# Alternating the matmuls of two products in a block-pipelined transformer layer on TensorE

## What was changed

In the steps from block 2 to block 14 the first product of a chunk and the tile of the second product are no longer one after the other: behind each 512-column matmul into `ps_h` come two 256-column matmuls into `ps_o`. The waits of the tile now stand before the chunk's first matmul, and the waits on `s_glo` before the first use of each chunk of the block before. The transposes of block `i + 1` move from within chunk 1 to the end of chunk 0. Step 1 and the last step stay as they were.

```diff
--- before.py
+++ after.py
@@ -689,9 +689,42 @@
                 if t % 2 == 1 or (last and t == 2):
                     ins.then_inc(s_o, 1)
 
+            def both_products(i, q, f, c, fprev, t):
+
+
+                r = 1 - q
+                pe.wait_ge(s_glo, HC * i + (c + 1 - HC))
+                if t % 2 == 0:
+                    pe.wait_ge(s_gated, 2 * (i - 1) + (t // 2 - 1))
+                terms = [(w, n, k) for n in (n_hi[q], n_lo[q]) for k in range(KD) for w in (w1_hi[f], w1_lo[f])
+                         if n is n_hi[q] or w is w1_hi[f]]
+                pairs = [(g, w, j) for j in range(HC)
+                         for g, w in ((g_hi[r], w2_hi[fprev]), (g_hi[r], w2_lo[fprev]), (g_lo[r], w2_hi[fprev]))]
+                for m, (w, n, k) in enumerate(terms):
+                    if c == 0 and w is w1_hi[f]:
+
+                        pe.wait_ge(s_nhi if n is n_hi[q] else s_nlo, KD * i + (k + 1))
+                    last_h = nc.tensor.matmul(ps_h[:, c, :], w[:, k, c * P:(c + 1) * P], n[:, k, :],
+                                              start=(m == 0), stop=(m == len(terms) - 1))
+                    if m == len(terms) - 1:
+                        last_h.then_inc(s_h, 1)
+                    for u in (2 * m, 2 * m + 1):
+                        g, v, j = pairs[u]
+                        if t == 0 and u % 3 == 0:
+                            pe.wait_ge(s_glo, HC * (i - 1) + (j + 1))
+                        last_o = nc.tensor.matmul(ps_o[:, t, :], g[:, j, t * P:(t + 1) * P], v[:, j, :],
+                                                  start=(u == 0), stop=(u == len(pairs) - 1))
+                if t % 2 == 1:
+                    last_o.then_inc(s_o, 1)
+
             def step(i, q, f, fprev, second=False, last=False):
 
-
+                if not second and not last:
+                    for c in range(HC):
+                        both_products(i, q, f, c, fprev, c)
+                        if c == 0:
+                            transposes(i + 1)
+                    return
                 tiles_after = ((0,), (1,), (), (2, 3)) if last else ((0,), (1,), (2,), (3,))
                 for c in range(HC):
                     first_product(i, q, f, c)
```

## What the kernel has to compute

```python
emb = silu(t) @ ada_w + ada_b
shift, scale, gate_msa = split(emb, 3, axis=1)
norm = layernorm(x) * (1.0 + scale[:, None]) + shift[:, None]
norm = where(m, norm, 0.0)
fwd = gelu_exact(norm @ ssm_w1 + ssm_b1) @ ssm_w2 + ssm_b2
bwd = flip(gelu_exact(flip(norm) @ bwd_w1 + bwd_b1) @ bwd_w2 + bwd_b2)
x = x + gate_msa[:, None] * where(m, fwd + bwd, 0.0)
ff_ada = silu(t) @ ffada_w + ffada_b
shift_mlp, scale_mlp, gate_mlp = split(ff_ada, 3, axis=1)
ff_norm = layernorm(x) * (1.0 + scale_mlp[:, None]) + shift_mlp[:, None]
ff_out = gelu_tanh(ff_norm @ ff_w1 + ff_b1) @ ff_w2 + ff_b2
return x + gate_mlp[:, None] * ff_out
```

## Baseline

| what | value |
|---|---|
| time, median of 3 runs | 219.68 us (219.6 to 220.82) |
| span of the profiled execution (its own time is not recorded apart from the three above) | 218.3 us |
| TensorE busy | 209.3 us (96%) |
| VectorE, ScalarE, GpSimd busy | 173.8, 133.6, 114.6 us |
| granted TensorE clock | full speed in all stretches from 20 to 210 us |
| chain that ended last: second product (L687), first product (L668), transposes (L655) | 40%, 36%, 6% of the span |
| GELU (L366), g_hi (L369), one half of n_hi (L361) | mean 655, 598, 600 ns |
| g_lo (L464), scaling of norm (L452), shift (L256) | mean 687, 1781, 2406 ns |
| TensorE's wait for g_lo at L687, in all | 0.4 us |

### Its profile

How to read it: one execution, slowest core, us unless ns; L and a number is a source line. 1 busy time by engine, 2 the same in 40 slices (tenths; PEclk the granted TensorE clock), 3 DMA queues, 4 the chain that set the end, 5 groups by cost and what they waited for, 6 DMA issues and landing times.

```text
span 218.3 us, 3691 instructions
## 1 busy us (share of the span) xinstructions
PE 209.3 (96%) x1325; PEld 183.9 (84%) x1325; DVE 173.8 (80%) x362; ACT 133.6 (61%) x233; POOL 114.6 (52%) x82
## 2 busy tenths in 40 slices
PE   7859999999999999999999999999999999999994
PEld 2437688799899989899989999899999999899993
DVE  3499995998979797899999798877888787554745
ACT  3357857485756749496497758494857667444600
POOL 1296663747264562947755553646474654424420
PEclk9999999999999999999999999999999999999999
DMA  5999680000000000000000000020202001020205
GB/s 178 277 374 354 196 275 22 0 3 2 0 0 3 0 2 2 0 0 0 3 0 0 0 3 0 2 101 0 96 0 96 0 17 80 0 96 0 96 3 192
DMA packets 7421, 13.48 MB, mean 62 GB/s; under 512 B 1136, under 2 KB 4592, under 8 KB 7408
## 3 DMA queue, kind: packets, MB, share of 16 engines
q1 hardware_dynamic: 7408, 13.31, 17.7%
HBM read 9.12 MB, written 4.19 MB: 61 GB/s over the span
## 4 chain that ended last, share of the span: by engine, by line
PE 83%; DVE 7%; DMA 3%; ACT 2%; POOL 2%; issue 1%; SPq 1%; DVEq 0%; POOLq 0%
PE ps_o L687 40%; PE ps_h L668 36%; PE ps_n L655 6%; DMA adab<-ada_b 3%; DVE g_lo L464 1%; DVE norm L452 1%; DVE n_lo L459 1%; ACT xhat L354 1%; POOL norm L271 1%; ACT n_hi L361 1%; DVE xhat L505 1%; POOL norm L275 1%; PE ps_n L687 1%; DVE stats L433 1%; DVE nmr L446 0%
## 5 line engine op out<-in xcount | busy, mean ns | idle before, releaser
L366 ACT ACTIVATE ps_h<-ps_h,b1s 128x512 f32<-128x512 f32 x64 | 42.0, 655 | 59.5 <-PE ps_h L668 59.3
L687 PE MATMUL ps_o<-w_hi,g_hi 128*128 128x256 f32 x252 | 72.3, 287 | 0.4 <-DVE g_lo L464 0.4
L687 PE MATMUL ps_o<-w_hi,g_lo 128*128 128x256 f32 x252 | 71.3, 283 | 0.0
L687 PE MATMUL ps_o<-w_lo,g_hi 128*128 128x256 f32 x252 | 71.3, 283 | 0.0
L250 POOL TENSOR_TENSOR gated<-gated,gateb 128x512 f32<-128x512 f32 x30 | 38.8, 1294 | 53.9 <-DVE gated L471 53.6
L464 DVE TENSOR_TENSOR g_lo<-ps_h,g_hi 128x512 fp32r<-128x512 f32 x64 | 43.8, 687 | 23.1 <-ACT g_hi L369 23.0
L668 PE MATMUL ps_h<-n_hi,w_hi 128*128 128x512 f32 x128 | 50.5, 394 | 0.6 <-ACT n_hi L361 0.6
L668 PE MATMUL ps_h<-n_hi,w_lo 128*128 128x512 f32 x128 | 50.7, 396 | 0.0
L687 PEld LDWEIGHTS ps_o<-w_hi,g_hi 128*128 128x128 f32 x252 | 48.1, 191 | 2.9 <-DVE g_lo L464 1.0
L687 PEld LDWEIGHTS ps_o<-w_lo,g_hi 128*128 128x128 f32 x252 | 48.2, 191 | 1.6
L687 PEld LDWEIGHTS ps_o<-w_hi,g_lo 128*128 128x128 f32 x252 | 48.1, 191 | 0.0
(11 more groups left out here) (57 smaller groups left out, 175.6 us busy)
## 6 DMA issues: line engine op xcount, KB each, us to landing
X<-x SPq DMA_DIRECT2D x7, 512.0 KB, 7.5
y<-X SPq DMA_DIRECT2D x7, 512.0 KB, 2.6
w<-ff_w SPq DMA_DIRECT2D x4, 256.0 KB, 6.3
adaw<-ada_w SPq DMA_DIRECT2D x3, 256.0 KB, 5.9
X<-x SPq DMA_DIRECT2D x2, 256.0 KB, 2.9
w<-ssm_w SPq DMA_DIRECT2D x2, 256.0 KB, 8.1
w<-bwd_w SPq DMA_DIRECT2D x2, 256.0 KB, 8.1
adaw<-ffada_w SPq DMA_DIRECT2D x1, 512.0 KB, 7.8
```

What stands on the lines that cost most here:

```text
L366: nc.scalar.activation(ps_h[:, c, :], ps_h[:, c, :], func, bias=b1s[:, f * HC + c:f * HC + c + 1]).then_inc(s_gelu, 1)
L687: ins = nc.tensor.matmul(dst, g[:, c, t * P:(t + 1) * P], w[:, c, :], start=(c == 0 and n == 0), stop=(c == HC - 1 and n == 2))
```

## Forecast, written ahead of the run

The prediction took the loop from transposes through chunk 1 and the other engines to the next transposes as the bound. To 219.7 us it added 8 (5 ordinary waits, 3 splitting and table): about 227.5 us, range 220.5 to 233.5.

## Measured

The edit cost 3.3% of the run time.

The changed kernel takes 227.01 us (226.53 to 228.73) against 220.01 us (219.6 to 220.82) before, a ratio of 1.033 with a 95% interval of 1.0293 to 1.0366. The span of the profiled execution went from 218.3 to 225.0 us, and TensorE's clock was granted in full in the stretch of the changed steps.

What follows compares the result with a forecast made beforehand.

Steps and rivals of the forecast that it cites:

- the loop becomes the bound: Chunk 1's end through GELU, norm and shift to the next transposes: needs 9.2 us, only about 8.8 of 12.16 left.
- The size of the ordinary wait: TensorE waiting at the transposes of each of twelve blocks: about 0.4 to 0.5 us each, 5 us together.
- The 3 us more for weight splitting and the activation table: Extra TensorE waiting in the blocks with weight splitting and the new activation table: about 3 us in all.
- alternating leaves TensorE's own sum as it is: Seams between 512- and 256-column matmuls: nothing lost or hidden there, so alternating should not change TensorE's total work time.
- The rival by which each matmul would become 5 to 8% faster: Alternating banks speed TensorE's matmuls and VectorE's freer order shortens the loop: near 214 us; faster by over 1%, chance 0.07.
- the shorter time for the last g_lo costs nothing: Last g_lo before its first reader in the second product: about 0.3 us less slack, counted as no cost.

## Review

### Why the kernel got slower, and how far the prediction held

**The main cause.** Between one block's transposes and the next runs a closed loop through all engines: transposes, the first product's chunk 1 (the second of its four parts), its GELU and the copies g_hi and n_hi on ScalarE, the normalised rows xhat on ScalarE, the scaling of norm on VectorE, the shift on GpSimd, transposes. The change lengthened it in two ways at once: the transposes were moved ahead of chunk 1, and the alternation put ten 256-column matmuls, 1.2 us, into chunk 1 before it is done. The loop then needs 12.68 us, TensorE's own work 12.09, and the difference is a wait at the transposes of each ordinary block. With the alternation kept and the transposes put behind chunk 1 the kernel took 219.12 us; with the transposes moved alone it took 220.77 us; with both, 227.01 us; with neither, 220.1. Neither part alone costs anything that the measurement can tell.

One link of this loop is not a matter of data. In one block of the changed kernel the transposes, which fill ps_n, run from 67.50 to 68.59; n_hi reads nothing but ps_n, yet it begins at 72.42: ScalarE's code has it behind the GELU of chunk 1, and ScalarE stands idle for 2.98 us ahead of that GELU. VectorE likewise makes nmr, which xhat needs, behind the g_lo of chunk 1, and it begins only at 73.17. No run changed these two orders, so what that would give is not known.

**That the loop becomes the bound: held.** The prediction said that some 8.8 us of a 12.16 us period were left for the way from the end of chunk 1 to the shift, and that this way takes 9.2 us. Measured in the changed kernel, it is 3.54 us from the transposes to the end of chunk 1 (said: 3.4) and 9.14 us from there to the next transposes, together 12.68. Taking 0.74 us out of the loop at the scaling alone, by moving GpSimd's addition of the bias behind the shift, brought most ordinary periods down to 12.08 to 12.17 us and the time to 221.67 us.

**The size of the ordinary wait: held, a little small.** Said were 0.4 to 0.5 us in each of twelve blocks, 5 us; ten ordinary periods grew by 0.50 us on average, which is a wait of some 0.57 us less the 0.07 us that TensorE's own work became shorter.

**The 3 us more for weight splitting and the activation table: failed.** The sum put 3 us on top for the blocks in which ScalarE splits weights and loads the new activation table, and only 1.1 us of it, one split, was read from the trace. This term was mis-sized. The two periods with splitting are 12.92 and 12.85 us long, together some 0.45 us over ordinary ones, and the one with the table load is 12.61 us, nothing over. The step left out that the scaling, when it comes later, no longer runs beside GpSimd's bias and is 0.74 us shorter, which gives back most of the 1.1 us of the split.

That the sum of about 227.5 us (its terms, 219.7 + 8, make 227.7) came so close to 227.01 is in part luck. The twelve periods grew by 6.4 us and not by 8: these 3 us were too much by some 2.5, the 5 us for the ordinary wait too little by some 0.9. The rest of the measured 7.0 us lies outside of the twelve periods and in the spread of the runs.

**That alternating leaves TensorE's own sum as it is: nearly.** It gains 0.07 us of 12.16 in an ordinary block. With the alternation kept and the transposes behind chunk 1, where no wait for the shift is left, the ratio to the kernel before is 0.9956 (0.9924 to 0.9987). The rival by which each matmul would become 5 to 8% faster did not come: a group of one 512-column and two 256-column matmuls takes 0.47 us, as the same three did one after the other.

**That the shorter time for the last g_lo costs nothing: nearly.** g_lo is the low part of the GELU's result, which the second product reads. In the changed steps TensorE waits for it only in the two blocks with splitting, 0.31 us each time.

### What to carry to other kernels

An engine that is busy 96% of the span has no slack of its own, but each loop through the other engines has some, and it can be read in the trace of before: from the end of one product to the moment its last consequence is ready, against the moment that it is needed. A reordering that keeps the work the same moves both ends; count for each loop how much later the first end comes and how much earlier the second is wanted, before counting anything else. Where two products are interleaved, both end later than the first did alone, and whatever depends on the first pays for it.

### What the runs showed of the hardware

The scaling of norm on VectorE, a product of two operands in SBUF, takes 1.21 to 1.23 us alone and 1.91 to 1.98 us where GpSimd's addition of the bias (1.29 us) has begun 0.40 to 0.46 us before it. In the one block of the changed kernel where the bias began 0.81 us before it, it takes 1.56 us. With the bias moved behind the shift it takes 1.21 to 1.23 us in every block. The Trainium skill, in the page SBUF — State Buffer, section "Who interferes with whom", says that a VectorE instruction with two SBUF inputs contends with a GpSimd instruction that reads SBUF, through a shared read interface, and that the order of issue decides which of the two blocks the other. The trace agrees in the main, for the case in which GpSimd is first: in a block of the changed kernel the bias runs from 75.20 to 76.49, and the scaling, begun at 75.61, ends at 77.57, about 1.1 us after the bias is done, so all but some 0.15 us of its work comes behind the bias.

TensorE's granted clock fell to 0.50, 1.2 GHz, in a part of each block where half of the second product was left out and the engine waited 1.4 and 0.8 us in each block, and the time rose from the 227 us of the full work to 235.89 us. With one wait of 0.5 us a block, in the changed kernel, it stayed at full speed. The Trainium skill, in the page TensorE: Matmul & The Clock Gate, section "What's actually happening", says that the gate has two rates, set by how busy TensorE has been; both rates are seen here.
